# Products of probs and values for two steps together, every second step, in an attention and experts kernel

**Profiler page.** One profiled execution on the slowest core, in us unless ns is written; L12 is line 12 of the kernel. 1 busy time (PEld: TensorE's weight loads), 2 busy tenths in 40 slices (PEclk: granted clock), 3 DMA queues, 4 the chain that ended last, 5 costly groups with the idle time before them and its releaser, 6 DMA issues.

```text
span 623.9 us, 12254 instructions
## 1 busy us (share of the span) xinstructions
PE 544.2 (87%) x3353; PEld 255.5 (41%) x3354; DVE 455.1 (73%) x1069; ACT 398.0 (64%) x662; POOL 262.7 (42%) x534
## 2 busy tenths in 40 slices
PE   3458999959999999999999999999999943999960
PEld 1212223323434344343434334433333233999950
DVE  8568887938788878878887887888786143777750
ACT  2302677737877786777678677767667812788850
POOL 6300322223555436455633644522240433277774
PEclk9855999979999999999999999999999965999995
DMA  6313113831131113112211411131110003121200
GB/s 158 81 57 106 45 52 104 252 105 50 46 90 58 46 41 115 53 49 67 80 42 39 116 54 52 53 98 41 43 55 2 0 18 86 37 70 56 63 35 15
DMA packets 32495, 40.96 MB, mean 66 GB/s; under 512 B 6158, under 2 KB 24769, under 8 KB 32460
## 3 DMA queue, kind: packets, MB, share of 16 engines
q1 hardware_dynamic: 29612, 36.05, 19.1%
q0 software_dynamic: 2272, 4.24, 2.0%
q10 hardware_dynamic: 576, 0.27, 0.1%
HBM read 28.64 MB, written 11.51 MB: 64 GB/s over the span
## 4 chain that ended last, share of the span: by engine, by line
PE 69%; DMA 7%; DVE 7%; issue 6%; POOL 5%; SPq 3%; ACT 2%; POOLq 0%; DVEq 0%; ACTq 0%
PE ps L1224 19%; PE ps L1205 19%; PE ps L1212 16%; DVE negm L709 3%; DMA out<-oT,out_number 2%; PE ps L1242 2%; PE ps L1462 2%; PE ps L1301 2%; PE ps L1231 1%; PE ps L1471 1%; POOL out L613 1%; PE ps L1272 1%; DMA ks<-k_parts 1%; DMA k_parts<-parts 1%; POOL frstd L601 1%
## 5 line engine op out<-in xcount | busy, mean ns | idle before, releaser
L709 DVE TENSOR_REDUCE negm<-ps 128x1 f32<-128x512 f32 x480 | 315.0, 688 | 75.8 <-PE ps L1205 74.1
L1026 ACT ACTIVATE probs<-ps 128x1024 f32<-128x1024 f32 x256 | 252.2, 1021 | 116.5 <-PE ps L1212 115.6
L1205 PE MATMUL ps<-ks,qs 96*128 96x512 bf16 x480 | 184.5, 389 | 12.7 <-DMA qs<-mrow 7.1
L1212 PE MATMUL ps<-qs,ks 96*128 96x512 bf16 x512 | 154.3, 385 | 0.2
L1224 PE MATMUL ps<-probs,vs 128*32 128x512 f32 x1024 | 137.3, 608 | 0.2 <-ACT probs L1026 0.2
L1205 PEld LDWEIGHTS ps<-ks,qs 96*128 96x128 bf16 x480 | 46.2, 98 | 169.7 <-DVE negm L709 141.4
L507 POOL CAST negm_p<-negm 128x16 bf16<-128x16 f32 x32 | 6.2, 195 | 148.1 <-DVE negm L709 121.8
L1212 PEld LDWEIGHTS ps<-qs,ks 96*128 96x128 bf16 x512 | 49.7, 99 | 44.9 <-ACT probs L1026 5.0
L1136 ACT ACTIVATE rest<-ps,probs 128x128 f32<-128x128 f32 x156 | 44.9, 381 | 12.5 <-PE ps L1462 12.3
L613 POOL DMA_INDIRECT out<-oT,out_number x36 | 37.2, 1033 | 15.6 <-issue 11.1
L1462 PE MATMUL ps<-rest,probs 128*128 128x128 f32 x312 | 42.8, 282 | 0.3 <-issue 0.3
(11 more groups left out here) (177 smaller groups left out, 610.9 us busy)
## 6 DMA issues: line engine op xcount, KB each, us to landing
qs<-q_parts SPq DMA_DIRECT2D x96, 96.0 KB
ks<-k_parts SPq DMA_DIRECT2D x32, 288.0 KB
q_parts<-parts SPq DMA_DIRECT2D x32, 96.0 KB, 2.3
k_parts<-parts SPq DMA_DIRECT2D x32, 96.0 KB, 2.4
probs<-routed SPq DMA_DIRECT2D x39, 65.0 KB, 1.8
x_sb<-z SPq DMA_DIRECT2D x8, 256.0 KB, 5.4
w_sb<-w SPq DMA_DIRECT2D x1, 2048.0 KB, 9.6
qs<-mrow SPq DMA_DIRECT2D x96, 4.0 KB
```

The lines of the kernel that those rows point to most:

```text
L709: V.tensor_reduce(negm[:, par, qb, j:j + 1], ps[:, 4 + qb % 2, :], AX.X, ALU.max, negate=True)\
L1026: A.activation(probs[:, k:k + 2, :], ps[:, 2 * jp:2 * jp + 2, :], ACT.Exp, scale=SCALE)\
L1205: T.matmul(ps[:, 4 + qb % 2, :], qs[:, g, j, P * qb:P * (qb + 1)], ks[:, g, j, :], start=True, stop=True).then_inc(sm["max_ok"], 1)
L1212: last = T.matmul(ps[:, j, :], ks[:, g, j, P * kc:P * (kc + 1)], qs[:, g, j, :], start=True, stop=True)
```

**Old kernel.**

| what | value |
| --- | --- |
| median of 3 runs | 625.81 us (625.6 to 627.1) |
| span of the profiled execution, first to last instruction | 623.9 us |
| TensorE (PE) busy | 544.2 us, 87% |
| VectorE (DVE) busy | 455.1 us, 73% |
| ScalarE (ACT) busy | 398.0 us, 64% |
| GpSimd (POOL) busy | 262.7 us, 42% |
| mean granted TensorE clock | 0.932 |
| PE's share of the chain that ended last | 69% |

**Reference program.**

```python
zn = (z - mu) / jnp.sqrt(var + 1e-05) * ln_w + ln_b
q, k, v = split(zn @ W_qkv + b_qkv)                       # 16 heads of 8 channels
attn = softmax(einsum('bhqd,bhkd->bhqk', q, k) * scale)   # 512 x 512 for each head
x = layernorm(z + z + heads(attn @ v) @ W_proj + b_proj)
pb = softmax(x @ gate_w + gate_b)                         # one expert of 8 for each token
out = layernorm(x + pb[top] * (gelu(x @ w1[top] + b1[top]) @ w2[top] + b2[top]))
```

**Patch.**

`probs` has a buffer for each of the four steps of a unit instead of two. The products of a step with the values no longer run one step later: those of steps 0 and 1 run together in step 2, those of steps 2 and 3 together in step 0 of the next unit. The exp of a step therefore waits for the products of the same step in the unit before. The projections that stood at the end of a step 1 or 3 run in the middle of the step after it, between the second and third scores; the gate logits move from step 1 to the middle of step 2 of the last unit of a sequence.

```diff
-        probs = sb("probs", [P, 2 * GRP, S])
+        probs = sb("probs", [P, QB * GRP, S])
...
-                if not (isinstance(s, int) and s == 0 and kc < 2):
-                    act.wait_ge(sm["pv_ok"], QB * s + kc - 1)
-                k = GRP * (kc % 2) + 2 * jp
+                if not (isinstance(s, int) and s == 0):
+                    act.wait_ge(sm["pv_ok"], QB * (s - 1) + kc + 1)
+                k = GRP * kc + 2 * jp
...
-                                    probs[:, GRP * (kc % 2) + j, :], start=(kc == 0), stop=(kc == QB - 1))
+                                    probs[:, GRP * kc + j, :], start=(kc == 0), stop=(kc == QB - 1))
...
+                if (g, kc) in PROJECT_AT and kc % 2 == 0 and not first:
+                    project(b - 1, PROJECT_AT[g, kc])
+                if first and (g, kc) == (3, 3):
+                    pe.wait_ge(pr["v_all_ok"][0], 2)
+
+            def second_halves(b, g, kc, first):
+
                 if not first:
-                    if (g, kc) in PROJECT_AT:
-                        project(b - 1, PROJECT_AT[g, kc])
-                    if (g, kc) == (3, 1):
+                    if (g, kc - 1) in PROJECT_AT and kc % 2 == 0:
+                        project(b - 1, PROJECT_AT[g, kc - 1])
+                    if (g, kc) == (3, 2):
                         gate_logits(b - 1)
-                elif (g, kc) == (3, 3):
-                    pe.wait_ge(pr["v_all_ok"][0], 2)
...
                         scores(s, g, kc, 0)
                         scores(s, g, kc, 1)
+                        if kc > 0:
+                            second_halves(b, g, kc, first)
+                        elif g > 0:
+                            second_halves(b, g - 1, QB, first)
                         ahead(kc, 1)
...
-                        if kc > 0:
-                            pv(s, g, kc - 1)
-                        elif not (first and g == 0):
-                            pv(s - 1, (g - 1) % NG, QB - 1)
+                        if kc == 2:
+                            pv(s, g, 0)
+                            pv(s, g, 1)
+                        elif kc == 0 and not (first and g == 0):
+                            pv(s - 1, (g - 1) % NG, 2)
+                            pv(s - 1, (g - 1) % NG, 3)
...
-            pv(UNITS - 1, NG - 1, QB - 1)
+            pv(UNITS - 1, NG - 1, 2)
+            pv(UNITS - 1, NG - 1, 3)
```

**Outcome.** New time over old: 1.0323, so slower.

The changed kernel takes 646.33 us (643.91 to 647.34) against 626.04 us for the kernel before beside it: 1.0323 times as long, with an interval of 1.0304 to 1.0342. That is 20.3 us slower, outside the forecast range.

What follows compares the result with a forecast made beforehand. TensorE was taken to bound the long middle stage, VectorE not far behind. Of 0.23 us saved a pair VectorE takes back most, leaving 64 x 0.09 = about 6 us: 620 us, range 612 to 629 us.

Steps and rivals of the forecast that it cites:

- TensorE's saving: Running the second probs-values group back to back saves 0.13 us filling and emptying plus 0.10 us on leaving: 0.23 us a pair.
- VectorE's forced idle time: During a double group of about 1.85 us VectorE drains only two maxima, idling at least 0.56 us; 0.8 us allowed with hand-over.
- A pair with residuals: Step pair with 5.77 us of VectorE work: 6.6 us forecast against 6.57 us now, so nothing won.
- The other pairs: Step pairs with 5.29 to 5.51 us of VectorE work have room for most of the 0.23 us; mean gain 0.09 us.
- ScalarE has room: ScalarE, busy 19.39 of 26.08 us in the middle stage, has room; four probs buffers free it from waiting on the values.
- The strongest way to a slower end: VectorE's forced idle time binds in nearly every pair, costing 0.1 us each: about 632 us; chance of slower 0.22.

**Why the prediction was wrong.**

The cause of the measured 20.3 us is that two groups of products back to back keep TensorE for 1.85 us. In that time VectorE, which takes the row maxima, gets no new maximum; the two PSUM banks of the maxima don't carry it over, it idles for 0.94 to 1.69 us a pair of steps (1.29 us on the mean of the eight pairs of a sequence), and TensorE then waits for VectorE's banks in the steps without values. With one group a step again, and the four buffers and moved projections kept, the kernel took 625.81 us: the pairing alone makes the loss. With VectorE's maxima over half of the columns, one sequence took 54.62 us against 54.47 us for the kernel before with the same maxima; with full maxima it was 57.68 us against 55.25 us. The lighter VectorE takes away 2.28 of the 2.43 us. Outside these middle sequences the cause is in part another: of the 20.3 us some 1.5 us lie in the first unit, where the granted clock stayed longer at the lower level, and some 1.6 us in the last two units, which have no maxima and where ScalarE runs dry behind the double groups.

- **TensorE's saving, 0.13 us inside a group and 0.10 us behind it:** the prices were right, the saving did not come. Two groups together take 1.85 us and one alone 0.99 to 1.00 us, which saves 0.13 us, and only one matmul a pair stands behind a group at 0.32 to 0.34 us instead of 0.22 us. But TensorE's busy time in a sequence stayed at 55.09 us against 55.11 us; the first maximum matmul behind a wait for VectorE takes 0.39 us (at 323.67 us) instead of 0.22 us, so that such waits use the saving up at least in part. The Trainium skill, page "TensorEngine Tiling (Array Packing)", section "Key Properties", says that changing the tiling mode drains TensorE; the extra 0.10 us behind each group in this trace fits that.
- **VectorE's forced idle time, "at least 0.56 us", allowed at 0.8 us:** this is the step that failed. It took two full maxima as waiting when the group starts, 1.28 us of work. In the trace the last maximum matmuls start 0.65 us apart, about as fast as VectorE reduces them (two in 1.28 us), so only about one is left: at 318.72 us, when the double group starts, VectorE has 0.75 us of maxima and 0.28 us of statistics left, and it idles from then until 320.93 us for 1.26 us, since behind the group the first new maximum takes another 0.34 us. The eight pairs of that sequence show 0.94 to 1.69 us, 1.29 us on the mean, where 0.8 us was allowed.
- **A pair with residuals at 6.6 us, "nothing is won there":** measured 6.86 us, which is 5.60 us of VectorE's work and the 1.26 us gap. The form of the sum was right, the gap was mis-sized.
- **The other pairs, with room for most of the saving:** wrong for the same reason. The two before the pair with residuals took 6.83 and 6.93 us, where the mean forecast from was 6.52 us. VectorE's work and gap in them are 5.77 + 0.99 and 5.33 + 1.41 us, 6.76 and 6.74 us, so TensorE's 6.5 us no longer set the end. The mean came out at 0.30 us lost a pair, not 0.09 us won.
- **ScalarE has room:** in the middle this held; TensorE's scores waited 5.1 us for it over the attention, as before (5.0 us). In the last two units, without maxima, it did not: they took 10.64 and 9.15 us for 9.30 and 8.86 us, and ScalarE idled up to 1.28 us behind a double group. With the maxima over half of the columns and their matmuls spaced out the waits for ScalarE rose to 30.6 us, and the time stayed at 625.39 us.
- **The strongest way to a slower end, about 632 us:** it named the right mechanism, VectorE's idle time in nearly every pair (six of the eight in a sequence), and priced it at a third of what it cost, 0.1 us instead of 0.30 us.

That three maximum matmuls follow one another is not the cause: spaced further apart, with full maxima, the kernel took 643.96 us. A maximum matmul between the two groups made it 653.05 us, since VectorE then had two gaps, 0.56 and 0.83 us, for one. Even with VectorE's maxima and ScalarE's exps both over half of the columns, the changed kernel was only 2.6 us ahead of the kernel before made light in the same way (614.08 against 616.68 us). So about half of TensorE's saving a sequence shows (0.87 us of 1.84 us). Of the other half 0.45 us are waits that TensorE still has; where the rest stays is not settled.

**What to carry to other kernels.**

A TensorE stretch that feeds no reader leaves that reader idle once its stock in the PSUM banks is used up, and the idle time costs something when the reader's work and gap together exceed TensorE's period. That stock is counted in the trace at the moment when the stretch starts, not taken as all the banks: with matmuls issued as fast as the reader takes them, two banks held about one reduction (0.75 us against 1.85 us here). In this kernel one group a step, which pays for entering and leaving the group twice as often, was 20.3 us faster than two groups at once. Where one engine is busy for the whole of a stage and a second one for 84% of it (22.03 of 26.08 us before), add the second engine's work and its forced gap for each period: 5.60 + 1.26 us was the new period of one pair.

**What the runs showed that was not expected.**

- The kernel before was not bound by TensorE alone: with VectorE's maxima over half of the columns it gained 7.9 us (618.1 us), though the chain of waits in its middle stage was all TensorE.
- Waits can move from one reader to the other at the same time: maxima over half of the columns in the changed kernel gave 624.95 us, and spacing the maxima as well gave 625.39 us, with the waits for VectorE down from 44.6 to 25.2 us and the scores' waits for ScalarE up from 5.3 to 30.6 us.
- The Trainium skill, page "Perfetto Trace Analysis", section "Optimization Strategy", reads a gap that repeats for a stretch as a possible lack of buffer space for the next tile. The changed kernel's trace fits that, with a VectorE gap of 0.94 to 1.69 us in pair after pair and two banks for the maxima; no run here gave the maxima a third bank.
